# Two gated feed-forwards: the output bias as a one-row product, the core's own tokens chosen by VectorE, and one inner slice between the two score products

### Which function is being tuned?

```python
x = x + attn_a(layernorm(x))          # 16 heads, circulant projections
x = x + ffn(layernorm(x))             # called F1 in the kernel
x = x + attn_b(layernorm(x))          # dense and top-k sparse attention, feed-forward, layer norms
x = x + ffn(layernorm(x))             # called F2 in the kernel

def ffn(hidden_states):               # S = 512, D = 128, F = 512
    k = int(S * 0.5)
    scores = einsum('bsd,d->bs', hidden_states, w_router)
    top_scores, top_idx = top_k(scores, k)
    weights = sigmoid(top_scores)
    selected = take_along_axis(hidden_states, top_idx[:, :, None], axis=1)
    h = gelu(einsum('bkd,df->bkf', selected, W1) + b1)
    processed = einsum('bkf,fd->bkd', h, W2) + b2
    return hidden_states with weights * processed added at top_idx
```

### What was edited?

It does three things. The bias b2 is no longer added to the residual by VectorE; a product of a row of 128 ones and the row b2 opens each PSUM bank of `out_of`. In F2 the own tokens are no longer turned by eight products with a masked identity and evicted by ScalarE; VectorE picks them from the two turned halves by the two loaded numbers. The score products become a piece of their own for each half; in F1 the first slice of `into` stands between them.

```diff
--- before.py
+++ after.py
@@ -157,6 +157,7 @@
         xnT.update(B=xnT["A"], L1=xnT["F1"], F2=xnT["F1"])
         rest = sb("rest", [P, T, D])
         xn_ownT = sb("xn_ownT", [P, HALF])
+        other_ownT = sb("other_ownT", [P, HALF])
         rest_own = sb("rest_own", [P, OWN, D])
         rest_other = sb("rest_other", [P, OWN, D])
         x_out = sb("x_out", [P, OWN, D])
@@ -182,6 +183,7 @@
         rank = sb("rank", [P, T])
         gate = sb("gate", [P, 3, T])
         table = sb("table", [P, 1])
+        ones = sb("ones", [1, P])
 
 
         qkT = sb("qkT", [R, 2, SEQ])
@@ -343,8 +345,11 @@
                     normalise("F1")
                     piece("turn", ("F1", 0))
                     piece("turn", ("F1", 1))
+                    piece("scores", ("F1", 0))
+                    piece("into", ("F1", 0, range(1)))
+                    piece("scores", ("F1", 1))
                     piece("route", "F1")
-                    piece("into", ("F1", 0, range(FT)))
+                    piece("into", ("F1", 0, range(1, FT)))
                     piece("into", ("F1", 1, range(FT // 2)))
                     piece("out_of", ("F1", 0))
                     piece("into", ("F1", 1, range(FT // 2, FT)))
@@ -380,6 +385,9 @@
             normalise("F2")
             piece("turn", ("F2", 0))
             piece("turn", ("F2", 1))
+            piece("scores", ("F2", 0))
+            piece("scores", ("F2", 1))
+            piece("own_turn", "F2")
             piece("route", "F2")
             piece("into", ("F2", 0, range(FT)))
             piece("out_of", ("F2", 0))
@@ -409,6 +417,7 @@
         @block.gpsimd
         def _(pool):
             pool.memset(warm[:, :], 0.0).then_inc(sem("warm_ready"), 1)
+            pool.memset(ones[:, :], 1.0).then_inc(sem("ones_ready"), 1)
             pool.memset(half[:, :], -0.5).then_inc(sem("pool_init"), 1)
             pool.memset(ident[:, :], 0.0).then_inc(sem("pool_init"), 1)
             pool.wait_ge(sem("pool_init"), 2)
@@ -646,15 +655,6 @@
                     turn_half(h, x1n if k == "L1" else xn[k], f"T_{k}", f"xnT_{k}", ready=f"xn_{k}")
                     if k == "B" and h == 0:
                         keep_warm(wide[1], WARM["F1"])
-                    if k == "F2" and h == 1:
-
-                        pe.wait_ge(sem("own_ready"), 3)
-                        pe.wait_ge(sem("y1_ready"), T)
-                        for i in range(OWN):
-                            for s in range(SHARE):
-                                last = pe.matmul(stb[0][:, i * P:(i + 1) * P], xn[k][:, s * OWN + i, :], ident_own[:, s, :],
-                                                 start=(s == 0), stop=(s == SHARE - 1))
-                        last.then_inc(sem("own_T"), 1)
                 elif name == "project_qk":
                     if k == "A":
                         pe.wait_ge(sem("w_first"), DMA)
@@ -722,13 +722,14 @@
                     token_product(proj_bank[h], ctxT, wo[k], f"proj_{k}", tiles_of(h))
                     if h and k == "A":
                         keep_warm(wide[0], WARM["norm"])
-                elif name == "route":
-                    pe.wait_ge(sem("wr_ready"), 1)
-                    take("misc", (f"ranked_{k}", 1))
-                    for h in range(2):
-                        pe.wait_ge(sem(f"xnT_{k}"), h + 1)
-                        last = pe.matmul(misc[:, tokens_of(h)], wr[:, :], xnT[k][:, tokens_of(h)], start=True, stop=True)
-                    last.then_inc(sem(f"score_{k}"), 1)
+                elif name == "scores":
+                    k, h = k
+                    if h == 0:
+                        pe.wait_ge(sem("wr_ready"), 1)
+                        take("misc", (f"ranked_{k}", 1))
+                    pe.wait_ge(sem(f"xnT_{k}"), h + 1)
+                    pe.matmul(misc[:, tokens_of(h)], wr[:, :], xnT[k][:, tokens_of(h)], start=True, stop=True
+                              ).then_inc(sem(f"score_{k}"), 1)
                 elif name == "into":
                     k, h, slices = k
                     w_in = ff1 if k == "L1" else w1
@@ -739,7 +740,7 @@
                         pe.wait_ge(sem("x1_ready"), TH * (h + 1))
                     if k == "F2":
                         pe.wait_ge(sem("act_L1"), 2 * FT)
-                    pe.wait_ge(sem("own_turned" if k == "F2" else f"xnT_{k}"), h + 1)
+                    pe.wait_ge(sem("own_turned" if k == "F2" else f"xnT_{k}"), 2 if k == "F2" else h + 1)
                     tokens = xn_ownT[:, :] if k == "F2" else xnT[k][:, tokens_of(h)]
                     for f in slices:
                         last = pe.matmul(hidden_at(k, h, f), w_in[:, f * P:(f + 1) * P], tokens, start=True, stop=True)
@@ -754,11 +755,16 @@
                         take("pv", ({"L1": "y1_ready", "F1": "x_ffn1"}[k], T))
                     elif k == "L1":
                         pe.wait_ge(sem("x_dense"), 2)
+                    if k != "L1":
+                        pe.wait_ge(sem("ones_ready"), 1)
+                        pe.wait_ge(sem("w_rows"), DMA)
+                        for i in tiles_of(h):
+                            pe.matmul(out_bank[i][:, 0:D], ones[:, :], rows["b2"][0:1, :], start=True, stop=False)
                     for f in range(FT):
                         pe.wait_ge(sem(f"act_{k}"), FT * h + f + 1)
                         for i in tiles_of(h):
                             last = pe.matmul(out_bank[i][:, 0:D], hT[:, f, i * P:(i + 1) * P], w_out[:, f, :],
-                                             start=(f == 0), stop=(f == FT - 1))
+                                             start=(f == 0 and k == "L1"), stop=(f == FT - 1))
                             if f == FT - 1:
                                 last.then_inc(sem(f"ffn_{k}"), 1)
                     if h:
@@ -819,9 +825,6 @@
                 if name == "turn":
                     k, h = k
                     evacuate(h, xnT[k], f"T_{k}", f"xnT_{k}")
-                    if k == "F2" and h == 1:
-                        act.wait_ge(sem("own_T"), 1)
-                        act.activation(xn_ownT[:, :], stb[0][:, 0:HALF], ACT.Copy).then_inc(sem("own_turned"), 1)
                 elif name == "project_qk":
                     r = ROUND[k]
                     act.wait_ge(sem("qk_proj"), 2 * r + 2)
@@ -1102,12 +1105,12 @@
             def rank_tokens(k):
 
                 steps = Steps(dve, f"route_steps_{k}")
-                tiles, scores, own, before, sum_ = T, misc, ident[:, :].unsqueeze(1), earlier, rest
+                tiles, scores, own, before = T, misc, ident[:, :].unsqueeze(1), earlier
                 if k == "F2":
-                    tiles, own, before, sum_ = OWN, ident_own[:, :, :], earlier_own, rest_own
+                    tiles, own, before = OWN, ident_own[:, :, :], earlier_own
                     dve.wait_ge(sem(f"rest_{k}"), 1)
                     choose_own(steps, rest_own[:, :, :], rest_other[:, :, :], rest, OWN)
-                dve.wait_ge(sem(f"score_{k}"), 1)
+                dve.wait_ge(sem(f"score_{k}"), 2)
 
                 by_tile = scores.rearrange("p (s t q) -> p t s q", t=tiles, q=P)
                 for i in range(tiles):
@@ -1127,9 +1130,6 @@
                                          ALU.is_lt, ALU.mult).then_inc(sem(f"ranked_{k}"), 1)
                 dve.wait_ge(sem(f"ranked_{k}"), 1)
                 dve.wait_ge(sem(f"rest_{k}"), 1)
-                for i in range(tiles):
-                    steps.did(dve.scalar_tensor_tensor(sum_[:, i, :], rows["b2"], gate[:, 2, i:i + 1],
-                                                       sum_[:, i, :], ALU.mult, ALU.add))
                 steps.wait()
 
             def piece(name, k):
@@ -1159,6 +1159,16 @@
                     else:
                         dve.scalar_tensor_tensor(x1[:, these, :], product, sig[:, 2:3], xn["B"][:, these, :],
                                                  ALU.mult, ALU.add).then_inc(sem("x_dense"), 1)
+                elif name == "own_turn":
+                    for h in range(SHARE):
+                        dve.wait_ge(sem(f"xnT_{k}"), h + 1)
+                        if h == 0:
+                            dve.tensor_scalar(other_ownT[:, :], xnT[k][:, tokens_of(h)], own_at[:, h:h + 1], None, ALU.mult
+                                              ).then_inc(sem("own_turned"), 1)
+                        else:
+                            dve.wait_ge(sem("own_turned"), 1)
+                            dve.scalar_tensor_tensor(xn_ownT[:, :], xnT[k][:, tokens_of(h)], own_at[:, h:h + 1],
+                                                     other_ownT[:, :], ALU.mult, ALU.add).then_inc(sem("own_turned"), 1)
                 elif name == "route":
                     rank_tokens(k)
                 elif name == "into" and k[0] == "L1":
```

### What did one profiled run look like?

How to read it: one execution, slowest core, us unless ns; L and a number is a source line. 1 busy time by engine, 2 the same in 40 slices (tenths; PEclk the granted TensorE clock), 3 DMA queues, 4 the chain that set the end, 5 groups by cost and what they waited for, 6 DMA issues and landing times. The chain is left out here.

```text
span 238.3 us, 4850 instructions; the slowest of 8 cores (234.2 to 238.3 us)
## 1 busy us (share of the span) xinstructions
PE 221.5 (93%) x1790; PEld 132.6 (56%) x1790; DVE 182.4 (77%) x398; ACT 146.8 (62%) x334; POOL 67.8 (28%) x206
## 2 busy tenths in 40 slices
PE   7899999999998899899989999999999998489995
PEld 2437666567754468532544545545556456367764
DVE  5489687677745369577999999999998999516766
ACT  2413675566666626365999999999999671230312
POOL 4200005100000030301536566565665720101240
PEclk9999999999999999999999999999999999758999
DMA  6930000000000000000000000000000000000000
GB/s 94 251 108 0 3 3 1 3 0 4 0 3 0 3 0 0 0 3 0 3 0 4 0 3 0 3 0 4 1 3 1 0 3 0 0 0 0 3 0 23
DMA packets 1655, 3.14 MB, mean 13 GB/s; under 512 B 352, under 2 KB 1248, under 8 KB 1632
## 3 DMA queue, kind: packets, MB, share of 16 engines
q1 hardware_dynamic: 1632, 2.83, 5.0%
HBM read 2.70 MB, written 0.13 MB: 12 GB/s over the span
## 5 line engine op out<-in xcount | busy, mean ns | idle before, releaser
L952 DVE TENSOR_REDUCE mpad<-sbank 128x2 f32<-128x1024 f32 x64 | 77.3, 1219 | 17.1 <-PE sbank L563 16.7
L794 ACT ACTIVATE pT<-low 128x512 f32<-128x512 f32 x122 | 67.0, 603 | 31.2 <-PE low L592 29.8
L592 PE MATMUL low<-qp,kx 32*128 32x256 f32 x488 | 79.0, 400 | 0.0
L563 PE MATMUL sbank<-kx,qm 32*128 32x512 f32 x256 | 72.3, 634 | 0.0
L592 PEld LDWEIGHTS low<-qp,kx 32*128 32x128 f32 x488 | 52.8, 184 | 6.6 <-ACT pT L794 2.4
L846 ACT ACTIVATE junk<-E,cand 128x512 bf16<-128x512 f32 x62 | 44.8, 738 | 0.2
L522 PE MATMUL sbank<-warm 128*128 128x512 bf16 x151 | 41.8, 392 | 2.4 <-POOL warm L411 1.4
L626 PE MATMUL pv<-pT,vp 128*32 128x256 f32 x512 | 34.1, 385 | 1.1 <-DVE ctxt L929 0.9
L563 PEld LDWEIGHTS sbank<-kx,qm 32*128 32x128 f32 x256 | 21.0, 183 | 21.0 <-issue 18.0
L522 PEld LDWEIGHTS sbank<-warm 128*128 128x128 bf16 x151 | 12.9, 100 | 23.1 <-issue 11.9
L626 PEld LDWEIGHTS pv<-pT,vp 128*32 128x32 f32 x512 | 13.5, 109 | 17.3 <-issue 9.4
(11 more groups left out here) (209 smaller groups left out, 272.6 us busy)
## 6 DMA issues: line engine op xcount, KB each, us to landing
w_B<-in_B SPq DMA_DIRECT2D x1, 896.0 KB, 11.1
row_pack<-in_rows SPq DMA_DIRECT2D x1, 704.0 KB, 8.8
w_A<-in_A SPq DMA_DIRECT2D x1, 576.0 KB, 9.7
x<-in_x SPq DMA_DIRECT2D x2, 128.0 KB, 3.5
w_first<-in_first SPq DMA_DIRECT2D x1, 206.0 KB, 5.8
out<-x_out SPq DMA_DIRECT2D x2, 64.0 KB, 1.6
colp<-in_colp SPq DMA_DIRECT2D x1, 0.5 KB, 10.9
own_at<-in_own_at SPq DMA_DIRECT2D x1, 1.0 KB, 9.9
```

The costliest lines, as they stand in the source:

```text
L563: last = pe.matmul(sbank[n % 2][:, c, :], qm[g][lines, tokens], kx[K_OF[g]][lines, :], start=True, stop=True)
L592: last = pe.matmul(st_bank(r, item)[:, kt % 2 * HALF:(kt % 2 + 1) * HALF], kx[K_OF[g]][lines, kt * P:(kt + 1) * P], qp[u % 2][lines, :], s ...
L794: act.activation(pT[u % 2][:, j, 2 * a:2 * a + 2, :], st_bank(r, n).rearrange("p (k q) -> p k q", q=HALF), ACT.Exp, scale=SCALE).then_inc( ...
L952: dve.tensor_reduce(lines[:, p % 2 * 2:p % 2 * 2 + 2, ONES_AT[g]], sbank[step % 2][:, :, :], AX.X, ALU.max, negate=True).then_inc(sem("max ...
```

### How fast was the old version?

| | |
|---|---|
| Time, median of 3 runs | 240.84 us |
| Profiled execution, its own time | 240.05 us |
| Span of its slowest core (core 4) | 238.3 us |
| TensorE busy (matmul) | 221.5 us, 93% of the span |
| VectorE busy | 182.4 us, 77% |
| ScalarE busy | 146.8 us, 62% |
| GpSimd busy | 67.8 us, 28% |
| First gated feed-forward (F1), in the span | about 85 to 96 us |
| Second gated feed-forward (F2) | about 229.5 us to the end |

### Did it help?

Slower: a run takes 1.0% more time than it did.

The changed kernel takes 243.07 us, the median of 4 runs (242.6 to 243.53), against 240.57 us (240.09 to 241.13) for the kernel before: a ratio of 1.0103, with a 95% interval of 1.0071 to 1.0135. That is 2.5 us more, outside the range that was forecast.

A forecast was written before the change was run, and what follows sets the result against it. It took TensorE's gapless work to bound the first feed-forward, and TensorE and VectorE to end together in the second. First +0.6 us, second about 0 (-0.5 selection, +0.45 bias products): 240.84 + 0.6 = 241.4 us, range 240.6 to 242.2.

The forecast's parts named there:

- Each one-row product costs 0.22 us, 0.88 us for the four of the first stage.: First feed-forward, TensorE: four one-row bias products add 4 x 0.22 = 0.88 us, if one row costs as much as 128.
- slower case: Both stages: each of six one-row products also stalls TensorE by 0.1 us switching to one row and back, giving 242.1 us.
- The inner slice starts the rest 0.29 us earlier.: First feed-forward: the slice fills TensorE's idle 0.43 us before the second score; the next starts about 87.65, not 87.94 us.
- VectorE has slack in the first stage; its four bias operations (1.14 us) are free to remove.: First feed-forward: VectorE waits for TensorE's last products before its second update at 94.58 us, so removing 1.14 us gains nothing.
- The selection by VectorE takes 0.35 + 0.48 us, and brings the inner products forward by 0.5 us.: Second feed-forward: VectorE's two operations end about 231.4 us, so inner products start near 231.48 instead of 231.98 us.
- In the second stage the removed bias of 0.61 us only becomes slack on VectorE.: Second feed-forward: VectorE's chain ended with TensorE's before the update at 235.54 us; losing 0.61 us of bias gains nothing.
- What ends last in the two stages is handed on to the end one for one.: Both changed stages are short chains, so any change in what ends last moves the kernel's end by the same amount.
- nearly free one-row products: Both stages: if the one-row bias products cost almost nothing, the kernel would take 240.4 us.

### Why was the prediction wrong?

The forecast was 241.4 us, +0.6 us in the first feed-forward and nothing in the second. Measured was 243.07 us: +1.30 and +1.19 us in these two stages, on cores at full clock.

**The main cause of the measured outcome is that the output bias b2 was put on TensorE as six one-row products.** In both stages TensorE already ran without a gap from the inner products to the end, and the products were added to that. With the bias back on VectorE alone the two stages were 1.79 us shorter, of the 2.49 us that the change had added. Most of that is not the work of the products but their one-row shape: made 128 rows high in the same places, behind the same waits, they left the stages 1.17 us shorter.

- *Each one-row product costs 0.22 us, 0.88 us for the four of the first stage.* This term was sized wrongly. 0.22 us is right for a product in a stream: doubling the one-row products added 0.89 us for four and 0.44 us for two, and 128-row products fit 0.22 us each. What was missed is about 0.4 us in each of the three places, 0.2 us on the way into one-row shape and 0.2 us on the way out, where the weight load no longer runs ahead of its product. The forecast's own slower case named such a stall, but at 0.1 us for each of six products, 0.6 us in all; it is paid per change of shape, and was 1.17 us. The Trainium skill, TensorEngine Tiling (Array Packing), Key Properties, says that changing the tiling mode drains TensorE. The trace agrees if a product of another height is such a change, which no row here names: the load of the first one-row product starts with its product at 89.97 us, after 0.33 us of idle, and with 128 rows that idle is gone.

- *The inner slice starts the rest 0.29 us earlier.* Right for TensorE: the second slice starts 2.02 us after the first eviction instead of 2.32 us. But it also delays the scores, and with them VectorE, by 0.14 us.

- *VectorE has slack in the first stage; its four bias operations (1.14 us) are free to remove.* Misread, without much effect on the sum. VectorE was not waiting before the second half's update at 94.58 us: from the start of its bias operations it was busy for 2.56 of 2.70 us. TensorE's product was ready only about 0.08 us before that update: its last record started 0.39 us ahead of it, against 0.31 us where VectorE does wait for it. It was a tie. With the bias on VectorE and the new order, VectorE alone set the end of the stage, 0.14 us later than before the change. So the inner slice was worth nothing as long as the bias stayed on VectorE.

- *The selection by VectorE takes 0.35 + 0.48 us, and brings the inner products forward by 0.5 us.* This step failed. The first operation took 0.97 us, and the inner products started 0.25 us later than before against the first eviction, where the forecast has them earlier. The operation met GpSimd's 1.27 us residual addition, which had started 0.45 us before it, and ended 0.15 us behind the end of that addition. With the addition held back it took 0.35 us and the stage was 0.62 us shorter; the inner products then started 0.36 us earlier than before the change. That is 0.14 us short of the forecast: the scores started 0.53 us after the first eviction's start, not 0.44 us, and took 0.98 us to the inner products, not 0.93 us. The 0.35 us had been read from the same kind of operation in the kernel before, which always waited for that addition and so never met it. The Trainium skill, SBUF — State Buffer, Who interferes with whom, says that VectorE and GpSimd share one pair of ports, that `tensor_scalar` can take it, and that whichever issues second blocks fully until the other is done. The trace agrees that the second one is held: 0.97 us, 0.15 us beyond the end of the addition on every core at full clock, and 0.35 us without it. It does not show that VectorE did nothing until that end, as the 0.15 us behind it are less than the 0.35 us that the operation takes alone.

- *In the second stage the removed bias of 0.61 us only becomes slack on VectorE.* Right: the gate was ready 1.30 us before TensorE's last products let the update start.

- *What ends last in the two stages is handed on to the end one for one.* Nearly. Behind the last update the changed kernel took 2.97 to 3.28 us to its end, the kernel before 2.79 to 2.86 us: the two output transfers landed 1.80 to 2.12 us after their issue instead of 1.55 to 1.69 us. With the bias back on VectorE, or with the own tokens made by TensorE again, this was gone; in the kernels with both parts of the change it was there on every core. Why is open.

Two side sums of the forecast do not follow from its own terms: its slower case adds up to 242.0 us and not 242.1, and nearly free one-row products would have given about 240.1 us and not 240.4. Neither bears on the outcome.

The parts add up. One-row shape 1.17 us, the meeting with GpSimd 0.62 us, and 0.70 us that stayed in the stages when both were mended (products 128 rows high, GpSimd's addition held back). The 0.70 us are the plain 6 x 0.22 = 1.32 us of the products, less 0.29 us that the slice saves and 0.36 us that the selection then saves, with two small terms that nearly cancel: 0.08 us of the first stage's growth went into the tie, and the second stage took 0.10 us more from its inner products to the update, 0.08 us of it in the inner products themselves (1.97 instead of 1.89 us, now that TensorE stands idle before them). The whole kernel with both mended took 241.24 us, 1.0049 times the kernel before.

### What carries over to other kernels?

Before work moves from one engine to another, look for the engine without a gap in that stage: an operation of 0.3 us on an engine with slack is cheaper than a product of 0.2 us on one that has none, and two engines that end within 0.1 us of each other are both the bound. One-row products in a stream of full-height ones cost the change of shape both ways (about 0.4 us here) on top of themselves; a bias that is already on all partitions can be added by a full-height product with 1/128 in every element. When an elementwise operation is moved on VectorE, see what GpSimd runs at its new time; how long it took at its old one does not tell.

### What did the runs show that was not expected?

The 0.61 us that VectorE lost to GpSimd do not appear as idle time: they are inside the operation's own duration (0.97 instead of 0.35 us), so no row shows a wait for GpSimd, and only the comparison with the same operation at another time does. The lengths of the two stages agreed within 0.02 us over all cores at full clock, while the comparable runs of one kernel spread over 1 to 3 us; an effect of 0.3 us in a stage could be read from a single execution. And the output transfers landed 0.1 to 0.5 us later in the changed kernel, behind the stages that were being read; nothing here shows why.
